# Router, sort and FFN of a macaron transformer block: centring, weight splitting, one-hot buffers and stack fills placed anew

**Trace summary.** How to read it: one execution, slowest core, us unless ns; L and a number is a source line. 1 busy time by engine, 2 the same in 40 slices (tenths; PEclk the granted TensorE clock), 3 DMA queues, 4 the chain that set the end, 5 groups by cost and what they waited for, 6 DMA issues and landing times.

```text
span 1208.4 us, 30053 instructions
## 1 busy us (share of the span) xinstructions
PE 975.4 (81%) x8156; PEld 722.0 (60%) x8221; DVE 860.5 (71%) x4056; ACT 508.1 (42%) x1137; POOL 503.0 (42%) x626
## 2 busy tenths in 40 slices
PE   2823899999864799989898999999882399989996
PEld 2811787767651466666666666666661178766774
DVE  7987666556545788888888889888857756545553
ACT  1223333333321366656565665666561233333332
POOL 8135666666643222212222222222000566666664
PEclk9999999999985799999999999999996589999999
DMA  8014111111118443433333333444302311111110
GB/s 254 0 49 97 39 38 38 40 37 39 36 48 216 111 109 102 106 102 91 101 96 100 90 99 93 106 107 107 81 3 65 84 39 38 36 34 39 37 39 21
DMA packets 77504, 89.67 MB, mean 74 GB/s; under 512 B 9276, under 2 KB 68292, under 8 KB 72416
## 3 DMA queue, kind: packets, MB, share of 16 engines
q1 hardware_dynamic: 68704, 71.46, 22.9%
q0 software_dynamic: 8704, 17.13, 5.3%
HBM read 58.88 MB, written 30.22 MB: 74 GB/s over the span
## 4 chain that ended last, share of the span: by engine, by line
PE 25%; issue 25%; DVE 19%; POOL 18%; DMA 5%; ACT 3%; POOLq 2%; SPq 1%; DVEq 1%; ACTq 0%
DVE bank L1070 6%; POOL prob L571 5%; POOL out L578 5%; POOL x L578 5%; DVE maxs L1070 3%; PE bank L1317 3%; PE bank L1385 3%; DMA q_stack<-negmaxT 3%; PE bank L1342 3%; POOL slot_ids L569 2%; PE bank L1361 2%; DVE prob L950 2%; PE bank L1368 2%; PE bank L1199 2%; PE bank L1347 1%
## 5 line engine op out<-in xcount | busy, mean ns | idle before, releaser
L1070 DVE CUSTOM_DVE_ANT_0 bank<-bank,mask_qk 128x256 f32<-128x256 f32 (+1 forms) x1024 | 331.2, 390 | 73.7 <-PE bank L1342 44.1
L763 ACT ACTIVATE prob<-bank 128x512 f32<-128x512 f32 x384 | 223.1, 601 | 80.1 <-PE bank L1361 61.7
L690 ACT COPY ffn_space<-bank 128x256 f32<-128x256 f32 x272 | 88.0, 376 | 289.9 <-PE bank L1258 289.9
L571 POOL DMA_INDIRECT prob<-token_rows,slot_ids x136 | 142.5, 1048 | 120.8 <-POOL slot_ids L569 70.1
L1036 DVE SCALAR_TENSOR_TENSOR ffn_space<-ffn_space,prob,bank 128x256 f32<-128x256 f32 x272 | 117.3, 473 | 55.3 <-ACT ffn_space L694 54.0
L1293 PE MATMUL bank<-down_s,ffn_space 128*128 x1088 | 152.3, 283 | 1.3 <-ACT ffn_space L690 1.3
L984 DVE TENSOR_SCALAR norm_space<-prob 128x128 f32<-128x128 f32 x136 | 48.8, 359 | 141.8 <-DMA prob<-token_rows,slot_ids 139.7
L1070 DVE DVE_READ_ACCUMULATOR2_ANT maxs<- 128x1 f32 x1024 | 143.3, 140 | 0.0
L1293 PEld LDWEIGHTS bank<-down_s,ffn_space 128*128 128x128 f32 x1088 | 131.9, 191 | 15.7 <-issue 7.4
L1342 PE MATMUL bank<-k_stack,q_stack 96*128 96x256 bf16 x512 | 96.4, 281 | 15.3 <-DMA k_stack<-qk_parts 9.5
L1258 PE MATMUL bank<-ident,ffn_space 128*128 128x128 f32 x544 | 86.1, 281 | 23.0 <-DVE ffn_space L1036 21.6
(11 more groups left out here) (189 smaller groups left out, 2074.1 us busy)
## 6 DMA issues: line engine op xcount, KB each, us to landing
q_stack<-qk_parts SPq DMA_DIRECT2D x32, 576.0 KB
k_stack<-qk_parts SPq DMA_DIRECT2D x96, 192.0 KB
qk_parts<-ffn_space SPq DMA_DIRECT2D x64, 192.0 KB, 2.4
token_rows<-rows SPq DMA_DIRECT2D x16, 528.0 KB, 8.4
rows<-x SPq DMA_DIRECT2D x8, 520.0 KB, 7.2
rows<-in_x SPq DMA_DIRECT2D x8, 512.0 KB, 7.2
prob<-token_rows,slot_ids POOLq DMA_INDIRECT x136, 2.6
x<-norm_space,slot_ids POOLq DMA_INDIRECT x68, 2.4
```

The lines of the kernel that those rows point to most:

```text
L571: g.indirect_dma_start(slot_rows[:, u, :], None, row_dram[r][:, :], bass.IndirectOffsetOnAxis(ap=slot_ids[:, u:u + 1], axis=0), bounds_che ...
L690: s_.copy(hidT[:, 1 - w, cols], HT[1 - w][:, cols]).then_inc(f_hTs, 1)
L763: s_.activation(dst, src[:, :], ACT.Exp).then_inc(st_free, 1)
L1070: ins = v_.tensor_tensor_reduce(src[:, j * keys:(j + 1) * keys], src[:, j * keys:(j + 1) * keys], mask_qk[:, 0:keys], 1.0, LEAST, ALU.add, ...
```

**Starting point.**

| | before |
|---|---|
| median of 3 runs | 1214.04 us |
| the profiled execution's own time | 1210.27 us |
| its span | 1208.4 us |
| busy: PE, DVE, ACT, POOL | 975.4, 860.5, 508.1, 503.0 us |
| last router logits copied out | near 66 us |
| GpSimd fills of the stacks (L532), 6 of them | 14.2 + 7.0 us, from 10.7 us on |
| one-hot compares of the first sort (L950), 32 of them | 12.0 + 11.3 us of DVE, from 90 to 111 us |
| products by tile number of the first sort (L550), 16 of them | 13.0 us of POOL |
| first gather of the first FFN | near 117 us |
| TensorE granted clock, whole span | 0.948 |

**Computes.**

```python
def layernorm(x, eps=1e-5):
    return (x - mean(x)) / sqrt(var(x) + eps)

def ffn(xf):                                  # xf: 8192 x 128
    macro = sigmoid(xf @ macro_w)             # 4 groups, the best one counts
    mv, mi = top1(macro);  mv = mv / (mv + 1e-9)
    micro = sigmoid(einsum('td,gde->tge', xf, micro_w))   # 2 experts a group, both count
    uv = micro / (sum(micro, -1) + 1e-9)
    w = (one_hot(mi) * mv)[:, :, None] * uv   # 8 experts
    h = silu(einsum('td,edf->tef', xf, gate_w)) * einsum('td,edf->tef', xf, up_w)   # f = 256
    return einsum('te,tef,efd->td', w, h, down_w)

def attention(x):                             # 32 x 256 x 128, 16 heads of 8
    scores = q @ k.T * attn_scale
    return softmax(where(chunk_mask, -inf, scores)) @ v @ Wo.T + bo

x = x + 0.5 * ffn(layernorm(x))
x = x + attention(layernorm(x))
x = x + 0.5 * ffn(layernorm(x))
```

**Patch.**

- The router's centring leaves VectorE: ScalarE does three of four tiles and GpSimd the fourth, as mean minus row, and the sign is turned back when ScalarE copies out the logits. The loop on VectorE is written out, one load awaited per eight tiles.
- GpSimd does its centring from the start of the router on, with the later constants between. The attention stacks are filled by twelve transfers that SyncE issues after the first sort, from two small tiles.
- The gate weights' high half and both low halves are made on VectorE; the up weights' low half after the first sort.
- The one-hot matrices have four buffers instead of two, lie in a stack of attention, and the four tiles of a step are now the innermost axis; tile numbers are bf16.
- In the FFN GpSimd's loop is written out, and gather and scatter take their row numbers from `ids` itself instead of from a copied column. The row buffers' fill is put ahead of the wait for the row numbers.

```diff
+HOTS = 4
...
-        tile_no = sb("tile_no", [P, NT])
+        iota = sb("iota", [P, P, INV], BF16)
+        tile_no = sb("tile_no", [P, NT], BF16)
...
-        slot_ids = sb("slot_ids", [P, RING], I32)
         r_max = sb("r_max", [P, NT])
...
+        mv = sb("mv", [P, 2, 4, 2])
...
-        N_WEIGHTS = 12
+        N_WEIGHTS = 10
+        N_FILLS = 12
...
         cum = sort_space[:, 3 * GROUPS * NT:4 * GROUPS * NT].rearrange("p (g t) -> p g t", g=GROUPS)
-        hot_space = sort_space[:, 0:INV * (P + SLOTS)].bitcast(BF16)
-        place_hot = hot_space[:, 0:2 * INV * P].rearrange("p (u c) -> p u c", c=P)
-        slot_hot = hot_space[:, 2 * INV * P:2 * INV * (P + SLOTS)].rearrange("p (u c) -> p u c", c=SLOTS)
+        hot_space = k_stack[1][:, :, :, :].rearrange("p u h t -> p (u h t)")
+        hot_at = [0, HOTS * INV * P, HOTS * INV * (P + SLOTS), HOTS * INV * (P + 3 * SLOTS)]
+        place_hot = hot_space[:, hot_at[0]:hot_at[1]].rearrange("p (w c u) -> p w c u", w=HOTS, u=INV)
+        slot_hot = hot_space[:, hot_at[1]:hot_at[2]].rearrange("p (w c u) -> p w c u", w=HOTS, u=INV)
         onehot = pv_s[:, 0, :].rearrange("p (g t) -> p g t", g=GROUPS)
         place = pv_s[:, 1, :].rearrange("p (g t) -> p g t", g=GROUPS)
-        slot_num = ffn_space[:, GROUPS * EF:GROUPS * EF + 2 * INV * SLOTS].bitcast(BF16).rearrange(
-            "p (u e c) -> p u e c", e=2, c=SLOTS)
+        slot_num = hot_space[:, hot_at[2]:hot_at[3]].rearrange("p (w e c u) -> p w e c u", w=HOTS, e=2, u=INV)
 
...
-            eng.sem_inc(waits_met, 1)
+            if not known(value):
+                eng.sem_inc(waits_met, 1)
 
         block = ctx.enter_context(nc.Block())
...
                     sp.dma_start(wr_s[:, 0:GROUPS], macro_w).then_inc(wr_in, 16)
                     sp.dma_start(wr_s[:, GROUPS:NLOG], micro_w).then_inc(wr_in, 16)
-            sp.dma_start(gate_raw, gate_w).then_inc(w_in, 16)
-            sp.dma_start(up_raw, up_w).then_inc(w_in, 16)
...
             sp.dma_start(scale_s[:, :], attn_scale.to_broadcast([P, 1])).then_inc(w_in, 16)
             sp.dma_start(bo_s[:, :], bo.to_broadcast([P, C])).then_inc(w_in, 16)
+            def fill_stacks():
+                sp.wait_ge(inv_used, STEPS)
+                sp.wait_ge(fill_ready, 1)
+                zeros = v_aug[64:KMAX, :, :, :].rearrange("p k h c -> p (k h c)")
+                for r in range(2):
+                    for stack in (q_stack[r], k_stack[r]):
+                        for u in range(2):
+                            sp.dma_start(stack[64:KMAX, u, :, :].rearrange("p h t -> p (h t)").bitcast(F32),
+                                         zeros).then_inc(stacks_ready, 16)
+                    for u in range(2):
+                        sp.dma_start(k_stack[r][KMAX:KROWS, u, :, :].rearrange("p h t -> p (h t)").bitcast(F32).rearrange(
+                            "p (a t) -> p a t", t=SEQ),
+                            att[KMAX:KROWS, :, :, :].rearrange("p q h d -> p (q h d)").unsqueeze(1).to_broadcast(
+                                [KROWS - KMAX, 8, SEQ])).then_inc(stacks_ready, 16)
+
...
+                sp.wait_ge(stacks_ready, 16 * N_FILLS)
                 write_parts(0, 0)
...
+            numbers_i = pos_i[:, :, :].rearrange("p c u -> p (c u)")
+            step(g.iota(pos_i[:, :, :], pattern=[[1, P], [0, INV]], base=0, channel_multiplier=0))
+            step(g.tensor_copy(iota[:, :, :], pos_i[:, :, :]))
+            step(g.iota(numbers_i[:, 0:NT], pattern=[[1, NT]], base=1, channel_multiplier=0))
+            step(g.tensor_copy(tile_no[:, :], numbers_i[:, 0:NT]))
+            step(g.iota(numbers_i[:, 0:1], pattern=[[1, 1]], base=0, channel_multiplier=1))
+            step(g.tensor_copy(part_no[:, :], numbers_i[:, 0:1]))
             step(g.memset(onesb[:, :], 1.0))
             step(g.memset(ones64[:, :], 1.0))
             step(g.affine_select(out=lower[:, :], in_=onesb[:, :], compare_op=ALU.is_gt, fill=0.0, base=0,
                                  pattern=[[1, P]], channel_multiplier=-1))
-            for k in range(GROUPS):
-                step(g.memset(group_no[:, :, k:k + 1], float(k - GROUPS)))
...
-                                         (mask_kq, -1, (slice(BLK, P), slice(0, BLK)), (slice(0, BLK), slice(BLK, P)))):
+            def more_constants():
+                for k in range(GROUPS):
+                    step(g.memset(group_no[:, :, k:k + 1], float(k - GROUPS)))
+                step(g.iota(slot_group[:, :], pattern=[[P, SLOTS]], base=0, channel_multiplier=0))
...
-                for stack, some, value in ((q_stack[r], slice(64, KMAX), 0.0), (k_stack[r], slice(64, KMAX), 0.0),
-                                           (k_stack[r], slice(KMAX, KROWS), TWO_BF16_ONES)):
-                    pairs = stack[some, :, :, :].rearrange("p u h t -> p (u h t)").bitcast(F32)
-                    step(g.memset(pairs, value))
-
-            step(g.memset(v_aug[:, :, :, :], 0.0))
-            for g4 in range(HEADS // BANDS):
-                k = g4 % 3
-                step(g.memset(v_aug[:, :, BANDS * g4:BANDS * (g4 + 1), 9 * k + 8:9 * k + 9], 1.0))
-            pool.sem_inc(stacks_ready, 1)
-
-            for k, (raw, hi, lo) in enumerate(((gate_raw, gate_hi, gate_lo), (up_raw, up_hi, up_lo))):
-                pool.wait_ge(weights_hi, k + 1)
-                g.tensor_tensor(lo[:, :], raw, hi[:, :].bitcast(F32), ALU.subtract).then_inc(weights_lo, 1)
+
+            def mask_copies():
+                for k in range(1, 4):
+                    step(g.tensor_copy(mask_kq[:, k * P:(k + 1) * P], mask_kq[:, 0:P]))
+
+            def fill_sources(q):
+                pool.wait_ge(r_xn[1], q)
+                step(g.memset(att[KMAX:KROWS, :, :, :], TWO_BF16_ONES))
+                step(g.memset(v_aug[:, :, :, :], 0.0))
+                pool.sem_inc(fill_ready, 1)
+
+            def ones_of_values():
+                pool.wait_ge(stacks_ready, 16 * N_FILLS)
+                for g4 in range(HEADS // BANDS):
+                    k = g4 % 3
+                    step(g.memset(v_aug[:, :, BANDS * g4:BANDS * (g4 + 1), 9 * k + 8:9 * k + 9], 1.0))
+                pool.sem_inc(ones_ready, 1)
+
+            def router():
+
+                def body(i, w):
+                    q = 2 * i + w
+                    wait_apart(pool, r_stats, 2 * q + 2)
+                    if not known(q) or q > 1:
+                        wait_apart(pool, r_xnT, q - 1)
+                    k = 3
+                    g.tensor_tensor(xn[:, w, k, :], mv[:, w, k, 0:1].to_broadcast([P, C]), tile(rows, 4 * q + k, 0, C),
+                                    ALU.subtract).then_inc(r_xn[1], 1)
+
+                low, high = slice(0, BLK), slice(BLK, P)
+                for i in range(NT // 8):
+                    for w in range(2):
+                        body(i, w)
+                    if i == 0:
+                        more_constants()
+                    if i == 1:
+                        mask(mask_qk, 1, (low, high), (high, low))
+                    if i == 2:
+                        mask(mask_kq, -1, (high, low), (low, high))
+                    if i == 3:
+                        mask_copies()
+                    if i == 4:
+                        fill_sources(2 * i + 2)
 
             def sort(r):
 
                 def numbers(i, w):
-                    step_ = 2 * i + w
-                    mine = slice(INV * w, INV * (w + 1))
+                    step_ = HOTS * i + w
                     wait_apart(pool, inv_slot, r * STEPS + step_ + 1)
-                    g.tensor_tensor(slot_num[:, mine, 1, :], slot_hot[:, mine, :],
-                                    tile_no[:, bass.ds(INV * step_, INV)].unsqueeze(2).to_broadcast([P, INV, SLOTS]),
+                    g.tensor_tensor(slot_num[:, w, 1, :, :], slot_hot[:, w, :, :],
+                                    tile_no[:, bass.ds(INV * step_, INV)].unsqueeze(1).to_broadcast([P, SLOTS, INV]),
                                     ALU.mult).then_inc(inv_tile, 1)
 
-                with pool.Fori(0, STEPS // 2) as i:
-                    for w in range(2):
+                with pool.Fori(0, STEPS // HOTS) as i:
+                    for w in range(HOTS):
                         numbers(i, w)
 
             def ffn(r):
@@ -560,40 +605,32 @@
 
                 def fetch(i, u):
 
-
...
-                        uses = loads(r, i, u)
-                        if not known(uses) or uses > 0:
-                            wait_apart(pool, f_scat[u], 16 * uses)
-                        g.tensor_copy(slot_ids[:, u:u + 1], ids[:, bass.ds(s, 1)]).then_inc(id_step, 1)
-                        wait_apart(pool, id_step, r * SLOTS + s + 1)
+                    if s < SLOTS:
+                        wait(pool, f_scat[u], 16 * loads(r, i, u))
                         g.indirect_dma_start(slot_rows[:, u, :], None, row_dram[r][:, :],
-                                             bass.IndirectOffsetOnAxis(ap=slot_ids[:, u:u + 1], axis=0),
```

(177 more changed lines are left out.)

23 lines of the change are left out of this document (3 added, 20 removed).

**Effect.** Change in run time: -3.9%.

The changed kernel takes 1167.55 us (median of 4 runs, 1164.7 to 1170.11) against 1215.22 us (4 runs, 1211.17 to 1217.37): a ratio of 0.9611, 95% interval [0.9576, 0.9646]. That is 48 us less where 80 were forecast, and outside the range. The profiled executions took 1170.11 and 1210.27 us, with spans of 1168.4 and 1208.4, so the two traces account for 40 us.

A forecast was written before the change was run, and what follows sets the result against it. TensorE was to pace the router, and the FFNs at 2.93 us a slot instead of GpSimd's 3.42. Savings of 17 + 8 + 10 + 3 + 44 + 3 = 85 us, less 5, gave 1134 us, range 1116 to 1152.

The forecast's parts named there:

- the one that set the attention loop's change at nothing: Attention: the forecast said four stages change and the attention loop hardly does; no time was counted for it.
- Router, 17 us off: Router: without fills and centring subtractions TensorE sets the pace, 2.45 us per four tiles, ending near 48 instead of 65.9.
- First sort, 14 us off: First sort: 8 us from product and compare at some 0.45, 5 from one-hot steps at about 1.1, 1.4 from the fill.
- the step that had the gate weights' low half made before the logits arrive: Before the first sort: rounding and subtracting the gate weights on VectorE was claimed to fit before the logits arrive.
- Second sort, 6.4 us off: Second sort: one-hot steps fall from 1.40 to about 1.1 us, 5 us off; the row buffers' fill leaves the path, 1.4.
- FFNs, 47 us off with their starts: Both FFNs: slots fall from GpSimd's 3.42 us to TensorE's 2.93, 22 us off each, plus about 1.5 at each start.
- The starts of the FFNs: Start of each FFN: about 1.5 us off, counted as 3 in the sum.
- 5 us taken back: Deduction from the sum: stack fills' transfers meet the first gathers, and VectorE has a remaining weight subtraction; 5 us.
- The way to slower: FFN: strided one-hot reads and different rhythm drop TensorE's clock; 50 slots add 110 us, about 1,240 us; chance slower 0.02.

**Why the prediction was wrong.**

**The main cause.** The step that failed is the one that set the attention loop's change at nothing. The loop's instructions are indeed the same, but it became 28.6 us slower (501.1 us before, 529.7 after, from the first maximum to the last). The change made VectorE's program ahead of that loop 54 instructions shorter. Each turn jumps back to the loop's top and waits some 3.2 us, in both kernels, until 2.0 to 2.3 us after a packet of code starts to arrive. In the changed kernel VectorE stopped a second time some 13 instructions further on, for 4.3 to 5.0 us, again until that long after the next packet; TensorE idled beside it, and its clock fell to 1.2 GHz, for 6.8 us in the turn that was looked at closely. The four stops are 18.1 us of the loss; how the rest divides was not taken apart. Turns took 70 to 73 us instead of 64. With 54 instructions that do nothing put ahead of the loop, and nothing else, the changed kernel took 1139.39 us instead of 1167.55, and the second stop was gone (the kernel before took 1213.13 us beside the one and 1215.22 beside the other). With 110 of them, which put some 31 instructions of the loop ahead of the place of the stop instead of 13, it took 1161.6 us with stops of 1.8 to 3.0 us. The kernel before, with 74 of them, which move its loop to the bad place, got the second stop (2.6 to 4.6 us) and took 1233.65 us instead of 1213.13.

The Trainium skill, page "Runtime: NRT & Kernel Launch", section "Instruction fetch mechanics", says that a taken branch whose target is outside the two pages held forces a fetch before execution goes on. The trace agrees: 3.2 us pass at each top. The same section of the Trainium skill also says that crossing from one page to the next is mostly hidden, in pages of 16 KiB. Here VectorE's queue moved about 8 KB a packet, and a crossing right behind a jump was a stop of 4.3 to 5.0 us a turn, so the measurement decides.

**The rest of the sum was nearly right in total.** Without that loss the changed kernel stands at 1139.39 us, where 1134 was forecast, inside its range of 1116 to 1152. Term by term:

- Router, 17 us off: it was 18.7. VectorE's subtractions had waited beside GpSimd's fills (6.67 us for four, against 0.87 for four without them); with both gone TensorE's 2.45 us per four tiles set the pace. The Trainium skill, page "SBUF — State Buffer", section "SBUF: two separate sides", says that GpSimd and certain VectorE operations exclude each other from a port for the length of an instruction; the trace agrees: the long VectorE operations end with the fills of 3.5 us (at 21.41 and 21.37 us, and again at 32.17 and 32.13).
- First sort, 14 us off (1.4 of them for a fill that lies behind the row numbers): it was 10.1. The two small operations did fall to 0.43 and 0.60 us, which gave 8, and a step of the one-hot loop fell from 1.40 to 0.99, which gave 6.6 where 5 were counted. GpSimd's product had been expected to set 1.1 us a step; it did not, VectorE stayed without a gap. What failed was the step that had the gate weights' low half made before the logits arrive. VectorE waited for two roundings, and the second is ScalarE's of the up weights, which comes behind its router work: 6.95 us of waiting, then a subtraction of 2.29, so that the logits were scaled at 51.6 us instead of some 47.6. That is 4 us.
- Second sort, 6.4 us off, again with 1.4 for the fill: it was 5.6 without it.
- FFNs, 47 us off with their starts: they were 15.8 and 19.4, together 35. The mechanism was right: with only the copied row numbers and GpSimd's rolled loop taken away, the kernel before took 1177.53 us instead of 1213.13. The term was mis-sized. 2.93 us was TensorE's pitch inside a turn of the ring; at each turn, once in 12 slots, a slot takes 4.81, in the kernel before too (146.77 to 151.58). That makes (11 x 2.93 + 4.81) / 12 = 3.09 us, and the transposes of the first FFN from 101.8 to 300.1 us, 64 intervals, give 3.10. Over the 46 slots of each FFN that is 7 us less than was counted, 15 us for both. From the first transpose to the last scatter the two FFNs became 16.5 and 17.3 us shorter, 34 where 44 were counted, so part of these 15 came back elsewhere.
- The starts of the FFNs, 3 us off and 2.8 for the fills of the row buffers, with 5 us taken back for the stack fills' transfers and the subtraction that VectorE still had to do: from the row numbers to TensorE's first transpose the first FFN took 7.2 us instead of 6.5 (85.4 to 92.6), the second 4.4 instead of 6.5. So 1.4 us came, and 4.4 of the 5 were indeed lost. In the first FFN GpSimd's gathers follow one another at 1.3 us instead of 2.1, but the first took 2.37 us to issue beside VectorE's subtraction and was waited for until 92.06, 5.5 us after its start, against 2.8 before (117.17 to 119.98), while the transfer engines were busy with the stack fills. No run took these two apart.
- The way to slower, a clock that falls in an FFN, did not come: the granted clock was 1.00 from 115 to 300 us. The clock did fall, but in attention, during VectorE's stops.

**What to carry to other kernels.**

A change that adds or takes away instructions ahead of a rolled loop moves the loop's place in its engine's program, and here that place alone decided over a stop of 4.3 to 5.0 us a turn. Before a stage that was not touched is counted as unchanged, or before a gain is put down to an edit, look at the tops of its loops for idle time to which the profile gives no cause; if it is there, a few dozen empty instructions in an idle stretch ahead of the loop are a cheap test. And take an engine's pitch over a whole turn of its loop, the jump included, not between two neighbouring slots.

**What had not been expected of the hardware.**

- A loop's place in the program was worth 28 us of 1168, with no other edit (1167.55 against 1139.39 us), and the same handle worked in the other direction on the other kernel (1213.13 to 1233.65).
- The second stop ended 4.5 to 6.5 us behind the first instruction of the turn in all twelve turns that had one (487.44 to 493.31, 623.82 to 629.30, 671.55 to 678.03), whether some 13 or some 31 instructions had run meanwhile. What it follows is the second packet of code: VectorE went on 2.0 to 2.3 us after it in all twelve. In the turn with the shortest distance (532.52 to 536.97) the packet came 4.5 us behind that of the top, where it was 6.0 in the turn of 487.44, and the stop was 2.57 us instead of 4.38. So the second block comes by its own time, and each instruction that the first block still holds hides part of the wait. In the kernel before the packet came as late (529.4 and 535.4), and VectorE had not reached the block's end. Why it comes so late stays open; the stack reads for attention run in the same stretch (the 16 transfer engines were 75% busy from 487 to 494 us), and no run took them away.
- TensorE's clock fell to its lower level within the stop of 4.38 us: 0.86 from 490 to 491 us and 0.50 up to 497, after TensorE had been busy 0.63 and 0.09 us in the two stretches of 1 us before. It came back near 497.5, when TensorE had worked without a gap since 495.
